# Second attention: shifted values in two buffers, head constants by DMA, two-part maxima, lags of 5, 7, 7 and 8 slots

## The chip, the cores and the metric

The kernel runs on one core of a Trainium2 chip. The metric is the device time of one execution in microseconds (us). The core has TensorE (PE in the rows; PEld is its weight load), VectorE (DVE), ScalarE (ACT), GpSimd (POOL) and SyncE (SP), each with an instruction queue of its own that is worked off in order, and 16 DMA engines. The engines share the on-chip memory SBUF; matmuls write to PSUM, which GpSimd does not use here.

## What is computed

A residual stream x of 4 x 1024 tokens and 128 features goes through six sublayers: a routed feed-forward layer, causal attention, the same feed-forward layer again, a second gated feed-forward layer, a second attention, and the gated layer again. The change touches the two attentions, the second one most:

```python
# second attention: 16 heads of 8 features, 4 batches, so 64 heads of 1024 x 1024 scores
S = jnp.einsum('bhnd,bhmd->bhnm', Q, K) / dh ** 0.5
W_tau = jax.nn.softmax(S, axis=-1)
W_sigma = 1.0 / ((1.0 + jnp.abs(S) / b_) ** 2 + t_ ** 2)
W_sigma = W_sigma / W_sigma.sum(axis=-1, keepdims=True)
f = 0.5 * (W_tau @ V) + 0.5 * (W_sigma @ V)      # per head
out = x + layernorm(f @ Wo.T + bo)
```

The first attention is a causal softmax attention over the same 64 heads.

## The kernel before

The program is a row of stages, each a block of five instruction streams that are written out by hand; semaphores order them. The stage that matters is `attend_both` (line 1671), the second attention.

**Tiling.** A head's scores are 8 strips of 128 keys (or queries) by 1024. Two strips are one *slot*, so a head is four slots and the stage has 256. Every engine's stream is a list of slots j; in slot j an engine works on several heads' pieces that lie some slots apart, the *lags*: the maxima of slot j, the absolute scores of slot j - LS, the softmax scores of slot j - LT, logarithm and exponential of slot j - LE, the weighting with the values of slot j - LP. Before, LS, LT, LE, LP are 6, 8, 8, 9.

**One slot of VectorE.** For each of its two strips: the row maximum of the scores in `pm` (L1964, into `mx`), then the absolute value of the scores in `pa` by clearing the sign bit (L1978, PSUM to `sg` in SBUF). Behind both stands one instruction (L1984) that turns the last 2 x 192 columns of the two strips into a * (a + c); its two tensor inputs are the same columns of `sg` in SBUF. GpSimd does the same for the first 2 x 832 columns (`CUT` = 832) in two instructions: `shifted` = a + c (L1759), then a * `shifted` (L1762). `shifted` is one buffer, so L1759 waits until the last L1762 is done (`sq_pool`).

**Once a head** come some short pieces. The eight maxima are turned to rows through TensorE, and VectorE splits their negatives into three bf16 parts (L1917, L1921, L1924, L1926, in three consecutive slots); three DMAs on SyncE send the parts into the operand stack `Q`. GpSimd copies the head's two constants (`parh`, L1748) and values (`Vh`, L1750); L1984 waits for `parh`. When a head's eight strips are weighted, ScalarE copies the sums from PSUM (`osb`, L1888), TensorE turns them, and VectorE divides and adds: reciprocal (L1939), softmax half times reciprocal (L1944, PSUM to `fw` in SBUF), other half times reciprocal (L1947, in place in PSUM), and the addition of the PSUM half and `fw` into `F`, which is the memory of `XNT` (L1951, in the next slot):

```python
nc.vector.tensor_tensor(F[...], o[:, :, 2:4, 0:DH], fw[...], ALU.add)
```

ScalarE's slot is exponential of a strip (L1881), logarithm of two strips (L1896), exponential of the second strip (L1881), exponential of two strips (L1900). `osb` stands between the first two of these.

**The first attention**, `attend_causal`, has 32 slots of two heads each. VectorE's maxima (L1657) share three PSUM buffers with the softmax scores. Its maxima are split in three parts too (L1618, L1622, L1625, L1627) and sent by six DMAs a slot (L1447).

Of the kernel before, what the change touches and what calls it, by code (L numbers as in the profile page):

```python
# [29 lines left out]
SPLIT = 3  # L30
PROD = SPLIT * SPLIT * DH
# [1299 lines left out]
def attend_causal(nc, tag, V, F, qd, kd, ident, stacks, cleared, masks):  # L1331
# [22 lines left out]
    with ExitStack() as ctx:  # L1354
# [6 lines left out]
        rows = m.sb("rows", [2 * TT, SPLIT, P], BF16)  # L1361
# [14 lines left out]
        ROW_LOADS = 16 * 2 * SPLIT  # L1376
# [26 lines left out]
        with nc.Block() as block:  # L1403
# [29 lines left out]
            def _(sp):  # L1433
# [8 lines left out]
                def send_rows(s, r):  # L1442
                    sp.wait_ge(rows_sb, s + 1)
                    for u in range(2):
                        for i in range(SPLIT):
# [25 lines left out]
            def _(pe):  # L1471
# [22 lines left out]
                def scores_tau(s, sm, j, y):  # L1494
# [8 lines left out]
                    for u in range(2):  # L1503
                        part = slice(HALF * u, HALF * u + PART_ROWS + SPLIT)
# [96 lines left out]
            def _(dve):  # L1601
# [8 lines left out]
                def part(s, it, j, n):  # L1610

                    top, rem = ptr[0:2 * TT, 0:P], ptr[0:2 * TT, P:2 * P]
# [6 lines left out]
                    else:  # L1619
                        dve.wait_ge(chain, 3 * s + n)  # L1620
                    if n == 1:
                        nc.vector.scalar_tensor_tensor(rem, top, -1.0, rows[:, 0, :], ALU.mult, ALU.subtract)\  # L1622
                            .then_inc(chain, 1)
                    if n == 2:
                        nc.vector.tensor_copy(rows[:, 1, :], rem).then_inc(chain, 1)  # L1625
                    if n == 3:
                        nc.vector.tensor_tensor(rows[:, 2, :], rem, rows[:, 1, :], ALU.subtract).then_inc(rows_sb, 1)  # L1627
# [19 lines left out]
                def body(it, j):  # L1647
                    sm, sr, so = at(it, j, 0), at(it, j, 1), at(it, j, LT + 1)
                    for y in range(NP):
# [10 lines left out]
                        if 3 <= y < 7 and sr is not None:  # L1660
                            part(sr, it, j, y - 3)
# [9 lines left out]
def attend_both(nc, tag, V, F, par, qd, kd, ident, stacks, cleared):  # L1671
# [8 lines left out]
    LS, LT, LE, LP = 6, 8, 8, 9  # L1680
    SC = DH ** -0.5
    CUT = 26 * T // 32
    with ExitStack() as ctx:
        m = Mem(nc, ctx, tag)
        Q, K = ([stack[:, r, :] for r in range(RING)] for stack in stacks)
        Vh = m.sb("Vh", [P, 2, TT, 32])
        parh = m.sb("parh", [P, RING, 2])
        mx = m.sb("mx", [P, 2, TT])
        rows = m.sb("rows", [TT, SPLIT, P], BF16)
        pt = [m.sb(f"pt{r}", [P, 2, T]) for r in range(4)]  # L1690
        sg = [m.sb(f"sg{r}", [P, 2, T]) for r in range(4)]
# [10 lines left out]
        stack_in = [m.sem(f"stack{r}") for r in range(RING)]  # L1702
        rows_in = [m.sem(f"rowsin{r}") for r in range(RING)]
# [29 lines left out]
        with nc.Block() as block:  # L1733

            @block.gpsimd
            def _(pool):
# [3 lines left out]
                def body(it, j):  # L1740
# [415 lines left out]
```

## Time and profile before

| | us |
|---|---|
| median of three runs | 3018.98 (3015.84 to 3020.03) |
| span of the profiled execution | 3051.4 |
| first attention in it, about | 279 to 745 |
| second attention in it, end of the first L1984 to end of the last | 1266.9 to 2763.5 |
| granted clock of TensorE in 1262 to 2775 | 0.99 of full speed |

The profiled execution has a span of 3051.4 us, 32.4 us (1.1%) above the median. Rows are read as follows: a group has its line in the kernel, engine, operation, output <- inputs, count, busy time in us and mean ns of one, and the idle time ahead of it with what ended it; a row of the timeline has its start and duration in us. VectorE's rows overlap a little: an instruction's row begins some 0.1 us before the row ahead of it ends when nothing holds it.

### The profile page before, as it was taken

How to read it: one execution, taken by the hardware profiler on the slowest of the kernel's cores; microseconds unless marked ns; L12 is line 12 of the kernel's file. 1: busy time of each engine (PE TensorE's matmuls, PEld its weight loads, DVE VectorE, ACT ScalarE, POOL GpSimd, SP SyncE). 2: the span in 40 equal slices, each digit the busy share in tenths (PEclk: the TensorE clock that was granted, in tenths of full speed). 3: DMA queues.
4: the chain of work that ended last, by engine and by line, in shares of the span. 5: the costliest groups of instructions: out<-in, count | busy, mean ns of one | idle time of the engine just before them, and what ended most of it. 6: DMA issues, size and time to landing. Idle time of an engine off the chain costs nothing. (4 is left out here: it accounts for less than half of the span.)

```text
span 3051.4 us, 61380 instructions
## 1 busy us (share of the span) xinstructions
PE 2463.0 (81%) x18614; PEld 1013.9 (33%) x18614; DVE 2491.2 (82%) x4239; ACT 2249.2 (74%) x2441; POOL 1975.4 (65%) x1364
## 2 busy tenths in 40 slices
PE   2645999998485995588888888888888888884798
PEld 2642333333383663122222222222222222222466
DVE  4566888885476667699999999999999999996765
ACT  4432777777363553399999999999999999994554
POOL 4420222222452661399999999999999999995365
PEclk9976999999596997699999999999999999997799
DMA  3213100100121002000000000000000000000000
GB/s 112 58 51 102 30 29 27 30 29 12 37 61 28 1 0 73 28 15 12 12 14 14 12 12 13 14 12 12 13 14 12 12 13 14 12 5 0 1 11 18
DMA packets 77122, 74.43 MB, mean 24 GB/s; under 512 B 16096, under 2 KB 57576, under 8 KB 76880
## 3 DMA queue, kind: packets, MB, share of 16 engines
q1 hardware_dynamic: 72720, 64.20, 7.1%
q0 software_dynamic: 4288, 8.82, 0.9%
q8 instruction: 58, 0.95, 0.1%
q14 instruction: 56, 0.46, 0.1%
HBM read 47.77 MB, written 24.42 MB: 24 GB/s over the span
## 5 line engine op out<-in xcount | busy, mean ns | idle before, releaser
L1762 POOL TENSOR_TENSOR a_sg<-a_sg,a_shifted 128x1664 f32<-128x1664 f32 x256 | 956.4, 3736 | 21.4
L1964 DVE TENSOR_REDUCE a_mx<-a_pm 128x1 f32<-128x1024 f32 x512 | 618.4, 1208 | 24.9 <-PE a_pm L1801 24.9
L1978 DVE TENSOR_SCALAR a_sg<-a_pa 128x1024 int32<-128x1024 int32 x512 | 614.3, 1200 | 4.4 <-PE a_pa L1801 4.4
L1881 ACT ACTIVATE a_pt<-a_pb 128x1024 f32<-128x1024 f32 x512 | 528.5, 1032 | 58.4 <-PE a_pb L1801 47.6
L1818 PE MATMUL a_po<-a_pt,a_Vh 128*32 128x512 f32 x2048 | 539.0, 605 | 2.4 <-ACT a_sg L1900 2.4
L1818 PE MATMUL a_po<-a_sg,a_Vh 128*32 128x512 f32 x2048 | 539.0, 605 | 0.0
L1896 ACT ACTIVATE a_sg<-a_sg,a_parh 128x2048 f32<-128x2048 f32 x256 | 515.9, 2015 | 0.1
L1759 POOL TENSOR_SCALAR a_shifted<-a_sg,a_parh 128x1664 f32<-128x1664 f32 x256 | 449.7, 1756 | 95.9 <-POOL a_sg L1762 49.9
L1900 ACT ACTIVATE a_sg<-a_sg 128x2048 f32<-128x2048 f32 x256 | 491.3, 1919 | 0.0
L1580 ACT ACTIVATE a_pt<-a_ring 128x1024 f32<-128x1024 f32 (+2 forms) x384 | 313.7, 846 | 165.6 <-PE a_ring L1507 162.3
L1801 PE MATMUL a_pm<-all_K,all_Q 96*128 96x512 bf16 x1024 | 317.5, 392 | 137.2 <-DVE a_mx L1964 122.1
L1657 DVE TENSOR_REDUCE a_mx<-a_ring 128x2 f32<-128x1024 f32 (+3 forms) x384 | 359.3, 955 | 75.5 <-PE a_ring L1490 51.3
L1801 PE MATMUL a_pa<-all_Q,all_K 96*128 96x512 bf16 x1024 | 311.1, 385 | 66.1 <-DVE a_sg L1978 65.8
L1415 POOL TENSOR_SCALAR_AFFINE_SELECT a_pt<-a_pt 128x256 f32<-128x256 f32 x256 | 104.1, 406 | 370.6 <-ACT a_pt L1580 370.3
L1801 PE MATMUL a_pb<-all_Q,all_K 128*128 128x512 bf16 x1024 | 307.1, 381 | 5.3 <-ACT a_pt L1881 5.0
L1984 DVE SCALAR_TENSOR_TENSOR a_sg<-a_sg,a_parh 128x384 f32<-128x384 f32 x256 | 208.5, 814 | 62.6 <-POOL a_parh L1748 55.7
L1801 PEld LDWEIGHTS a_pm<-all_K,all_Q 96*128 96x128 bf16 x1024 | 63.7, 98 | 532.0 <-DVE a_mx L1964 511.7
L1524 PE MATMUL a_po<-a_pt,a_Vh 128*32 128x384 f32 (+3 forms) x1920 | 190.7, 435 | 1.9 <-POOL a_pt L1415 1.8
L901 ACT ACTIVATE f_sg<-f_psg 128x512 f32<-128x512 f32 x176 | 104.5, 595 | 118.0 <-PE f_psg L860 118.0
L955 DVE TENSOR_TENSOR f_su<-f_psu,f_sg 128x512 f32<-128x512 f32 x144 | 98.7, 688 | 80.2 <-PE f_psu L860 73.9
L1507 PE MATMUL a_ring<-all_Q,all_K 51*128 51x512 bf16 (+2 forms) x768 | 131.9, 342 | 36.9 <-DVE a_mx L1657 31.6
L1801 PEld LDWEIGHTS a_pa<-all_Q,all_K 96*128 96x128 bf16 x1024 | 69.9, 97 | 269.1 <-DVE a_sg L1978 237.2
(272 smaller groups left out, 4603.7 us busy)
## 6 DMA issues: line engine op xcount, KB each, us to landing
all_Q<-q_parts SPq DMA_DIRECT2D x256, 48.0 KB
all_K<-k_parts SPq DMA_DIRECT2D x256, 48.0 KB
k_parts<-p_parts SPq DMA_DIRECT2D x16, 384.0 KB, 2.6
all_Q<-a_rows SPq DMA_DIRECT2D x384, 2.0 KB
e_recs<-routed_rows SPq DMA_DIRECT2D x70, 64.5 KB, 1.8
n_xn<-expert_rows SPq DMA_DIRECT2D x16, 256.0 KB, 4.6
q_parts<-p_parts SPq DMA_DIRECT2D x16, 192.0 KB, 2.3
q_parts<-p_parts SPq DMA_DIRECT2D x8, 384.0 KB, 2.6
```

What stands on the lines that cost most here:

```text
L1580: nc.scalar.activation(pt[n % 4][:, :, ga:gb, c * P:CH], of_weight(y)[:, :, 0:(gb - ga) * width].rearrange("p u (g n) -> p u g n", n=width ...
L1657: nc.vector.tensor_reduce(mx[:, j % 2, half, :, strip_at(t)], of_maximum(y)[:, :, 0:min(CH, (t + 1) * P - half * CH)], AX.X, ALU.max).then ...
L1759: nc.gpsimd.tensor_scalar(shifted[:], buf[:, :, 0:CUT], b2, 1.0, ALU.add, ALU.mult)\
L1762: nc.gpsimd.tensor_tensor(buf[:, :, 0:CUT], buf[:, :, 0:CUT], shifted[:], ALU.mult)\
L1801: last = nc.tensor.matmul(out[:, lo:lo + CH], lhsT[0:rows_, t * P:(t + 1) * P], rhs[0:rows_, lo:lo + CH], start=True, stop=True)
L1818: last = nc.tensor.matmul(po[32 * q:32 * q + 32, :], Vh[:, ((j - lag) // PER) % 2, t, :], wts[:, i, half * CH:(half + 1) * CH], start=(t = ...
L1881: nc.scalar.activation(pt[(j - LT) % 4][:, i, :], pb[:], ACT.Exp, scale=SC)\
L1896: nc.scalar.activation(buf[:], buf[:], ACT.Ln, bias=parh[:, ((j - LE) // PER) % RING, 1:2]).then_inc(ln_done, 1)
L1900: nc.scalar.activation(buf[:], buf[:], ACT.Exp, scale=-1.0).then_inc(sig_done, 1)
L1964: nc.vector.tensor_reduce(mx[:, (j // PER) % 2, t:t + 1], pm[:], AX.X, ALU.max)\
L1978: nc.vector.tensor_scalar(sg[(j - LS) % 4][:, i, :].bitcast(I32), pa[:].bitcast(I32), SIGN_OFF, None, ALU.bitwise_and).then_inc(abs_done, 1)
L1984: nc.vector.scalar_tensor_tensor(buf[:, :, CUT:T], buf[:, :, CUT:T], parh[:, ((j - LS) // PER) % RING, 0:1], buf[:, :, CUT:T], ALU.add, AL ...
```

## The change

In both attentions the negated maxima are split in two bf16 parts instead of three (`MAX_PARTS`), so two short VectorE instructions and one row DMA (first attention: two) go for each group of maxima.

In the second attention moreover:

- `shifted` is two buffers, laid into a weight buffer that is no longer needed; GpSimd's addition of a slot waits for the multiplication of the slot before the last one (`s - 1`);
- `CUT` is 816 instead of 832: GpSimd takes 2 x 816 columns, VectorE 2 x 208;
- the head's constants and values come by two DMAs on SyncE, a head ahead, into rings of four; GpSimd's two copies go, and the waits are for those DMAs (`head_in`);
- the lags are 5, 7, 7, 8;
- ScalarE's copy `osb` stands behind the logarithm;
- a head's output is three VectorE instructions: reciprocal, one multiplication of both halves from PSUM into a larger `fw`, and an addition whose two inputs are both in `fw`. All three stand in one slot.

```diff
-    LS, LT, LE, LP = 6, 8, 8, 9
+    LS, LT, LE, LP = 5, 7, 7, 8
-    CUT = 26 * T // 32
+    CUT = 51 * T // 64
-        fw = m.sb("fw", [P, 4, 2, DH])
+        fw = m.sb("fw", [P, 4, 4, DH])
...
-                    if (j - LS) % PER == 0:
-                        if some(h, 2):
-                            pool.wait_ge(pv_done, TT * (h - 1))
-                        nc.gpsimd.tensor_copy(parh[:, ((j - LS) // PER) % RING, :], par[:, h, :])\
-                            .then_inc(par_ready, 1)
-                        nc.gpsimd.tensor_copy(Vh[:, ((j - LS) // PER) % 2, :, 0:DH + 1], V[:, h, :, :])\
-                            .then_inc(vh_ready, 1)
-                    buf = sg[(j - LS) % 4]
-                    if some(s):
-                        pool.wait_ge(sq_pool, s)
-                    pool.wait_ge(par_ready, h + 1)
+                    buf, sums = sg[(j - LS) % 4], shifted[(j - LS) % 2]
+                    if some(s, 2):
+                        pool.wait_ge(sq_pool, s - 1)
+                    if (j - LS) % PER == 0:
+                        pool.wait_ge(head_in[ring(j, LS)], HEAD_LOADS * rounds(it, j, LS))
...
+                def load_head(h, r, wait):
+                    if wait:
+                        sp.wait_ge(pv_done, TT * (h - RING) + TT)
+                    sp.dma_start(Vh[:, r, 0:WIDE], V[:, h].rearrange("p t d -> p (t d)")).then_inc(head_in[r], 16)
+                    sp.dma_start(parh[:, r, :], par[:, h, :]).then_inc(head_in[r], 16)
...
                     if n == 1:
                         dve.wait_ge(rz_done, h + 1)
                         if some(h):
                             dve.wait_ge(f_done, h)
-                        nc.vector.tensor_tensor(fw[:], o[:, :, 0:2, 0:DH], scale[:, :, 0:2], ALU.mult)\
-                            .then_inc(weighed, 1)
+                        nc.vector.tensor_tensor(fw[:], o[:, :, :, 0:DH], scale, ALU.mult).then_inc(weighed, 1)
                     if n == 2:
-                        nc.vector.tensor_tensor(o[:, :, 2:4, 0:DH], o[:, :, 2:4, 0:DH], scale[:, :, 2:4], ALU.mult)\
-                            .then_inc(weighed, 1)
-                    if n == 3:
-                        dve.wait_ge(weighed, 2 * h + 2)
-                        nc.vector.tensor_tensor(F[:, :, h, :].rearrange("p (s c) d -> p s c d", s=2),
-                                                o[:, :, 2:4, 0:DH].rearrange("p c s d -> p s c d"),
-                                                fw[:].rearrange("p c s d -> p s c d"), ALU.add)\
-                            .then_inc(f_done, 1)
+                        dve.wait_ge(weighed, h + 1)
+                        tau, sigma = (fw[:, :, 2 * k:2 * k + 2].rearrange("p c s d -> p s c d") for k in range(2))
+                        nc.vector.tensor_tensor(F[:, :, h, :].rearrange("p (s c) d -> p s c d", s=2), tau, sigma,
+                                                ALU.add).then_inc(f_done, 1)
```

VectorE's order where the first head's output is formed, before (names: `a_sg` absolute scores, `a_parh` head constants, `all_XNT` the memory of `F`; ISA and branch rows belong to the loop that begins there):

```order
L1944 TENSOR_TENSOR a_fw<-a_ptr,a_rz 128x64
L1978 TENSOR_SCALAR a_sg<-a_pa 128x1024
L1984 SCALAR_TENSOR_TENSOR a_sg<-a_sg,a_parh 128x2x192
L1947 TENSOR_TENSOR a_ptr<-a_ptr,a_rz 128x4x2x8
L1723 UNCONDITIONAL_BRANCH
L1723 ISA
L1963 ISA
L1964 TENSOR_REDUCE a_mx<-a_pm 128x1
L1950 ISA
L1951 ISA
L1951 TENSOR_TENSOR all_XNT<-a_ptr,a_fw 128x8x8
```

The same place on VectorE in the changed kernel:

```order
L1947 RECIPROCAL a_rz<-a_ptr 128x16
L1978 TENSOR_SCALAR a_sg<-a_pa 128x1024
L1967 TENSOR_REDUCE a_mx<-a_pm 128x1
L1952 TENSOR_TENSOR a_fw<-a_ptr,a_rz 128x128
L1978 TENSOR_SCALAR a_sg<-a_pa 128x1024
L1985 SCALAR_TENSOR_TENSOR a_sg<-a_sg,a_parh 128x2x208
L1956 TENSOR_TENSOR all_XNT<-a_fw 128x8x8
```

The addition has moved up from behind the next slot's first maximum to the place directly behind the slot's square, and reads `a_fw` alone.

GpSimd's order at the beginning of the stage, before:

```order
L1737 MEMSET a_Vh 128x512
L1748 COPY a_parh<-all_par 128x2
L1750 COPY a_Vh<-all_V 128x8x9
L1759 TENSOR_SCALAR a_shifted<-a_sg,a_parh 128x1664
L1762 TENSOR_TENSOR a_sg<-a_sg,a_shifted 128x2x832
```

And in the changed kernel, where `all_f0w` is the memory of the two `shifted` buffers:

```order
L1744 MEMSET a_Vh 128x4x23
L1758 TENSOR_SCALAR all_f0w<-a_sg,a_parh 128x1632
L1761 TENSOR_TENSOR a_sg<-a_sg,all_f0w 128x2x816
L1758 TENSOR_SCALAR all_f0w<-a_sg,a_parh 128x1632
L1761 TENSOR_TENSOR a_sg<-a_sg,all_f0w 128x2x816
```

The two copies, which before stand ahead of the addition in every fourth slot, are gone; the stream is addition and multiplication in turn.

## Rows read from the trace of the kernel before

**Rows 1.** Second attention: length, busy PE, PEld, DVE, ACT, POOL (xcount), clock, DMA, GB/s.

```profile
1262.00:2775.00 1513.00, 1332.79 (x7455) 342.07 (x7455) 1435.25 (x1773) 1464.06 (x1087) 1425.85 (x638) 0.99 0.04 12
```

**Rows 2.** Timeline of GpSimd: start, us, line, operation, [idle before <- releaser].

```profile
2013.58 3.74 POOL L1762 TENSOR_TENSOR a_sg<-a_sg,a_shifted 128x1664 f32<-128x1664 f32 x1
2017.28 0.17 POOL L1748 COPY a_parh<-all_par 128x2 f32 x1
...
2017.71 1.98 POOL L1759 TENSOR_SCALAR a_shifted<-a_sg,a_parh 128x1664 f32<-128x1664 f32 x1
2019.78 3.75 POOL L1762 TENSOR_TENSOR a_sg<-a_sg,a_shifted 128x1664 f32<-128x1664 f32 x1
2023.78 1.68 POOL L1759 TENSOR_SCALAR a_shifted<-a_sg,a_parh 128x1664 f32<-128x1664 f32 x1 [0.26 <-POOL a_sg L1762]
2025.54 3.73 POOL L1762 TENSOR_TENSOR a_sg<-a_sg,a_shifted 128x1664 f32<-128x1664 f32 x1
```

**Rows 3.** Timeline of VectorE in the same stretch.

```profile
2017.56 0.62 DVE L1984 SCALAR_TENSOR_TENSOR a_sg<-a_sg,a_parh 128x384 f32<-128x384 f32 x1 [0.86 <-POOL a_parh L1748]
...
2022.97 0.97 DVE L1984 SCALAR_TENSOR_TENSOR a_sg<-a_sg,a_parh 128x384 f32<-128x384 f32 x1
2023.86 0.22 DVE L1947 TENSOR_TENSOR a_ptr<-a_ptr,a_rz 128x64 f32<-128x64 f32 x1
2024.00 1.21 DVE L1964 TENSOR_REDUCE a_mx<-a_pm 128x1 f32<-128x1024 f32 x1
2025.13 0.21 DVE L1951 TENSOR_TENSOR all_XNT<-a_ptr,a_fw 128x64 f32 x1
2025.26 1.21 DVE L1978 TENSOR_SCALAR a_sg<-a_pa 128x1024 int32<-128x1024 int32 x1
...
2028.76 0.93 DVE L1984 SCALAR_TENSOR_TENSOR a_sg<-a_sg,a_parh 128x384 f32<-128x384 f32 x1
```

**Rows 4.** Groups by line in the second attention.

```profile
L1762 POOL TENSOR_TENSOR a_sg<-a_sg,a_shifted 128x1664 f32<-128x1664 f32 x256 | 956.4, 3736 | 21.4
...
L1888 ACT ACTIVATE a_osb<-a_po 128x512 f32<-128x512 f32 x63 | 37.7, 598 | 25.1 <-PE a_po L1818 25.1
...
L1926 DVE TENSOR_TENSOR a_rows<-a_ptr,a_rows 8x128 bf16<-8x128 f32 x64 | 17.2, 269 | 0.0
```

**Rows 5.** Timeline behind the second attention (`project_out`): VectorE and GpSimd together.

```profile
2811.76 2.32 DVE L1251 TENSOR_TENSOR o_t<-o_rs 128x8 f32<-128x8 f32 x1
2814.11 2.26 DVE L1252 TENSOR_TENSOR o_t<-o_t,o_ve 128x8 f32<-128x8 f32 x1
...
2810.79 3.27 POOL L1216 TENSOR_TENSOR o_y<-o_y,all_lw 128x1024 f32<-128x1024 f32 x1 [2.96 <-DVE o_y L1256]
2814.02 2.33 POOL L1212 TENSOR_TENSOR all_X<-all_X,all_lb 128x1024 f32<-128x1024 f32 x1
```

**Rows 6.** Timeline of `ln_transposed`, eight instructions on either engine, and eight with GpSimd idle.

```profile
1160.23 3.06 DVE L156 TENSOR_SCALAR n_xn<-all_X,n_mv,n_rstd 128x128 f32<-128x128 f32 x8
...
1160.66 3.37 POOL L178 TENSOR_TENSOR all_X<-all_X,n_xn 128x128 f32<-128x128 f32 x8 [15.98 <-DVE n_xn L156]
...
2829.80 2.13 DVE L156 TENSOR_SCALAR n_xn<-all_X,n_mv,n_rstd 128x128 f32<-128x128 f32 x8
```

**Rows 7.** Timeline of VectorE at the beginning of the second attention, before any absolute value.

```profile
1258.99 1.23 DVE L1964 TENSOR_REDUCE a_mx<-a_pm 128x1 f32<-128x1024 f32 x1 [0.94 <-PE a_pm L1801]
...
1261.35 1.23 DVE L1964 TENSOR_REDUCE a_mx<-a_pm 128x1 f32<-128x1024 f32 x1 [0.94 <-PE a_pm L1801]
```

**Rows 8.** Timeline of the first attention: one wait at its beginning, then its steady part.

```profile
302.42 0.40 PE L1485 MATMUL a_ring<-all_K,all_Q 48*128 48x256 bf16 x2 [3.18 <-DMA all_Q<-a_rows]
...
511.15 0.27 DVE L1625 CAST a_rows<-a_ptr 16x128 bf16<-16x128 f32 x1
511.56 0.96 DVE L1657 TENSOR_REDUCE a_mx<-a_ring 128x2 f32<-128x768 f32 x1
...
511.24 0.28 PE L1490 MATMUL a_ring<-a_step,a_unit 64*128 64x128 bf16 x4
```

More of the change, by code:

```diff
@@ L30 @@
 SPLIT = 3
+MAX_PARTS = 2
 PROD = SPLIT * SPLIT * DH
@@ L1444, in send_rows @@
                     for u in range(2):
-                        for i in range(SPLIT):
+                        for i in range(MAX_PARTS):
                             row = HALF * u + PART_ROWS + i
@@ L1619, in part @@
                     else:
[L1620 to L1625, printed above, removed]
-                    if n == 3:
-                        nc.vector.tensor_tensor(rows[:, 2, :], rem, rows[:, 1, :], ALU.subtract).then_inc(rows_sb, 1)
+                        dve.wait_ge(chain, s + 1)
+                        nc.vector.scalar_tensor_tensor(rows[:, 1, :], top, -1.0, rows[:, 0, :], ALU.mult, ALU.subtract)\
+                            .then_inc(rows_sb, 1)
                 def output(s, n):
@@ L1659, in body @@
                                                     AX.X, ALU.max).then_inc(max_red, 1)
-                        if 3 <= y < 7 and sr is not None:
+                        if 3 <= y < 3 + MAX_PARTS and sr is not None:
                             part(sr, it, j, y - 3)
@@ L1685, in attend_both @@
         Q, K = ([stack[:, r, :] for r in range(RING)] for stack in stacks)
-        Vh = m.sb("Vh", [P, 2, TT, 32])
+        Vh = m.sb("Vh", [P, RING, WIDE - DH - 1 + 32])
         parh = m.sb("parh", [P, RING, 2])
         mx = m.sb("mx", [P, 2, TT])
-        rows = m.sb("rows", [TT, SPLIT, P], BF16)
+        rows = m.sb("rows", [TT, MAX_PARTS, P], BF16)
         pt = [m.sb(f"pt{r}", [P, 2, T]) for r in range(4)]
         sg = [m.sb(f"sg{r}", [P, 2, T]) for r in range(4)]
-        shifted = m.sb("shifted", [P, 2, CUT])
+        shifted = [scratch[:, 4 * CUT * r:4 * CUT * (r + 1)].bitcast(F32).rearrange("p (i n) -> p i n", i=2)
+                   for r in range(2)]
         osb = m.sb("osb", [P, CH])
         rz = m.sb("rz", [P, 4, 4])
-        fw = m.sb("fw", [P, 4, 2, DH])
+        fw = m.sb("fw", [P, 4, 4, DH])
         pm = m.ps("pm", [P, T])
@@ L1702, in attend_both @@
         stack_in = [m.sem(f"stack{r}") for r in range(RING)]
+        head_in = [m.sem(f"headin{r}") for r in range(RING)]
         rows_in = [m.sem(f"rowsin{r}") for r in range(RING)]
@@ L1882, in body @@
                                 .then_inc(tau_exp, 1)
+                        if se is not None:
+                            buf = sg[(j - LE) % 4]
+                            if i == 0:
+                                if (j - LE) % PER == 0:
+                                    act.wait_ge(head_in[ring(j, LE)], HEAD_LOADS * rounds(it, j, LE))
+                                act.wait_ge(sq_pool, se + 1)
+                                act.wait_ge(sq_dve, se + 1)
+                                nc.scalar.activation(buf[:], buf[:], ACT.Ln,
+                                                     bias=parh[:, ring(j, LE), 1:2]).then_inc(ln_done, 1)
+                            else:
+                                act.wait_ge(ln_done, se + 1)
+                                nc.scalar.activation(buf[:], buf[:], ACT.Exp, scale=-1.0).then_inc(sig_done, 1)
                         if i == 0 and so is not None and (j - LP - 1) % PER == PER - 1:
```

91 lines of the change are left out of this document (40 added, 51 removed).

## The prediction

> **What bounds the kernel now.** I read three views, and the reader can follow in that order. First the busy times of the second attention, half of the kernel: DVE, ACT and POOL are each busy for 94 to 97% of it [rows 1]. That looks like three bounds at once, so the timelines must say who waits for whom.
>
> On POOL, the multiplication L1762 and the addition L1759 alternate with next to no idle time. From L1762 to L1762 it is 25.54 - 19.78 = 5.76 us in an ordinary slot, and 19.78 - 13.58 = 6.20 in the one slot of a head that holds the two copies [rows 2]. A head is 3 x 5.76 + 6.20 = 23.48 us.
>
> On DVE, look at L1984, the one instruction of a slot that reads two tensors from SBUF. It takes 0.62 us at 2017.56, with no L1762 in flight, but 0.97 at 2022.97 and 0.93 at 2028.76 [rows 3]. L1762 ends at 19.78 + 3.75 = 2023.53, and L1984 ends at 2023.94, 0.41 later; the next pair gives 2029.27 and 2029.69, 0.42 later [rows 2, 3]. So L1984 waits until L1762 is done, then needs 0.42. Going the other way, L1759 is held by L1984: wherever it is issued (2017.71 behind an unhindered L1984, 2023.78 beside a hindered one) it ends 1.51 to 1.52 us after L1984's end: 2019.69 - 2018.18, 2025.46 - 2023.94 [rows 2, 3]. DVE's two-input square and POOL take turns.
>
> A slot, counted between ends of L1984, is thus 1.52 (L1759) + 0.08 (gap) + 3.74 (L1762) [rows 4] + 0.42 = 5.76. POOL and this square set the time; DVE's remaining spare time sits inside the lengthened L1984 and in a wait of 0.86 once a head for `parh` [rows 3].
>
> **The change, part by part.** *Smaller CUT.* 32 of 1664 columns leave POOL: L1762 3.74 to 3.67, L1759 1.52 to 1.49; L1984 gets 32 of 384 more, 0.42 to 0.45. A slot becomes 1.49 + 0.08 + 3.67 + 0.45 = 5.69, a gain of 0.07.
>
> *Two `shifted` buffers.* They remove POOL's gap of 0.26 ahead of L1759 [rows 2]. But L1759 ends 1.52 after L1984 whether it was issued early or late, so the gap only covered DVE's 0.42. I take nothing for it; bounds 0 and 0.26 a slot.
>
> *Copies off POOL.* The slot of 6.20 becomes an ordinary one: 0.44 a head. The DMAs that replace them are issued by SP for the next head, four slots (23 us) before use, so they are hidden; uncovered they would cost a wait like the 0.86, at most.
>
> *Short DVE pieces.* Two part instructions a head go (0.27 each [rows 4], 0.2 between starts), one output instruction goes (0.13 between starts, 2025.13 to 2025.26 [rows 3]), one grows from 64 to 128 columns. Does this reach the end? DVE's own chain behind an L1984 is -0.08 (the next row starts before the end), 4.63 (four PSUM instructions: 28.76 - 24.00 less L1951's 0.13 [rows 3]) and 0.65 (L1984, unhindered): 5.20, plus at most 0.40 of short pieces in one slot: 5.60. POOL's 5.69 is longer, so this saving only lengthens the wait in L1984: nothing.
>
> The Trainium skill ("VectorE: DVE Perf Modes", section "Rules for kernel authors") advises to "Minimize op *count*, not sems"; by that alone this is the gain of a rival below; these rows don't support it, since DVE waits for POOL in most slots.
>
> *The moved addition, the term that decides.* Before, L1951 had one input in PSUM and took 0.21 with POOL busy [rows 3]. Its successor reads both inputs from `fw` in SBUF and stands directly behind L1984, just when L1759 is pending. What a short two-input instruction costs there, the trace shows elsewhere: L1251, 8 columns wide, took 2.32 us and ended at 2814.08, with L1216 ending at 2814.06; L1252, issued 0.09 after L1212 began, took 2.26 and ended 0.02 after it [rows 5]. And who goes first if both are pending? Where eight instructions of each engine compete, DVE's take 3.06 us instead of 2.13 with POOL idle, and POOL's eight take 3.37, 0.42 each: they alternate [rows 6]. L1984 has just had its turn, so POOL's addition is next, and the moved one waits to its end: 1.49 + about 0.09 after L1984's end. Behind it are queued the next slot's maximum and absolute values, and TensorE waits for those. That slot is 1.50 + 4.63 + 0.65 = 6.78 instead of 5.69. POOL then idles about a microsecond, since its next addition needs the absolute values.
>
> The Trainium skill ("SBUF — State Buffer", section "Who interferes with whom") says a DVE instruction with two SBUF inputs contends with a GpSimd instruction that reads SBUF, and whoever issues first holds the shared port for the whole instruction. [rows 5] agree for an instruction of 8 columns; the rule is silent on who follows when both wait, which I take from [rows 6].
>
> *Lags.* One slot less without absolute values at the beginning: two maxima at 1261.35 - 1258.99 = 2.36 [rows 7]: 4.7 us less.
>
> *ScalarE's copy.* It waited 25.1 us in 63 heads for TensorE [rows 4]; ACT is not the bound, so nothing. It now comes behind the logarithm; the strip that needs `osb` free stands behind three more score products on TensorE.
>
> *First attention.* Two short DVE instructions a slot go, but the maximum behind the conversion at 511.15 starts at 511.56, just behind TensorE's product (511.24 + 0.28 = 511.52) [rows 8]: nothing in the steady part; if DVE set the pace, 32 x 0.4 = 13 us, the bound. At the beginning TensorE waits 3.18 for the rows [rows 8], which come earlier with fewer DMAs: 3 us less.
>
> *Sum.* A head is 3 x 5.69 + 6.78 = 23.85 against 23.48: the addition costs 1.09, the other edits give back 0.72. The stage has 255 intervals; before, they took 1496.6 us (1266.9 to 2763.5, ends of the first and last L1984, from the table). Sixty-one additions fall while maxima still run: 61 x 6.78 + 194 x 5.69 = 1517.4, so +20.8. With -4.7 and -3 it is +13: span 3064, and against the median, which lies 32 us under the profiled span, 3019 + 13 = 3032.
>
> **Rivals.** *The addition isn't held* (its 64 columns slip in before POOL's). Every slot is then 5.69: 255 x 5.69 = 1451, -45.6, in all -53: 2966. A head would be 22.76, near what ACT needs (1464 of 1513 busy), so at best that. For it: the instruction is short, and issued 0.1 before L1984 ends. Against: [rows 5, 6].
>
> *DVE's instruction count decides.* A head gives back 0.2 + 0.2 + 0.13 - 0.07 (larger `fw`) - 4 x 0.03 (wider L1984) = 0.34, 22 us in 64 heads; the first attention gives 13, the two beginnings 7.7: 2976. Against: the waits in L1984.
>
> *POOL gets two turns.* The gap between L1759 and L1762 is only 0.08; if the addition misses it, it waits 3.75 more: 61 x 3.75 = 229 more, 3261. Or L1759, now without its gap, goes ahead of the waiting L1984: L1984 then ends 1.6 + 0.45 behind L1762, such a slot is 7.3, the one after it DVE's 5.3, 6.3 on average against 1496.6 / 255 = 5.87: 255 x 0.43 = 110 slower, 3130. Against: L1251 got its turn although L1212 was already issued (2814.02) [rows 5].
>
> *The change doesn't shorten POOL at all.* Without the 0.07 of CUT my sum is +31: 3050, the upper end of my own case.
>
> **How the numbers follow.** The forecast, the addition held once, has 0.82; not held 0.08; count decides 0.04; two turns 0.06. Within the forecast, 1.58 for the hold may be 1.3 to 1.7 (-17 to +7 us over 61), and the first attention may give up to 13: 3005 to 3052, centre 3032. That range holds some 0.78 of the whole; the rivals lie outside it. A measurement of this kernel can tell some 0.2% (6 us) from no change. Slower than 3025: 0.69 (0.63 from the forecast, all of two turns); within 3013 to 3025: 0.16; faster 0.15 (0.12 from the two faster rivals).
>
> **What would show it.** In the changed trace the addition into `all_XNT` should take about 1.65 us instead of 0.21, in 61 of 64 heads, ending just behind POOL's addition; L1985's wait for `parh` is gone; ends of L1985 are 5.69 apart in three slots and 6.78 in the fourth, and POOL idles once a head. If the addition stays at 0.2, a head near 22.8 and 2966 follow. If three slots are not near 5.69, my chain of turns is wrong.

## The result, and the profile after

The changed kernel takes 2972.7 us (2970.2 to 2973.7), against 3019.4 us for the kernel before on the same chip: a ratio of 0.9846, 95% interval 0.9832 to 0.986. It is faster by 46.7 us, where 3032 us and "slower" were forecast. 2972.7 lies near two of the rivals, "the addition isn't held" (2966) and "VectorE's count decides" (2976); the time alone doesn't tell them apart, the intervals between the squares do.

The profiled execution after has a span of 2970.4 us. The span before (3051.4) is 81 us longer, and 36 of these lie in stretches that the change doesn't touch: the first attention begins at 279.0 us before and 258.8 after, and from its last score product to the second attention's first it is 479.2 us before and 463.5 after. So the two traces are compared stage by stage. Busy times of the second attention (length, busy PE, PEld, DVE, ACT, POOL with counts, granted clock, DMA share, GB/s), the answer to [rows 1]:

```profile
1226.00:2690.00 1464.00, 1316.51 (x7300) 346.75 (x7431) 1444.24 (x1580) 1446.41 (x1085) 1440.21 (x512) 1.00 0.05 14
```

GpSimd in the stretch that answers to [rows 2] (start, duration, engine, line, operation):

```profile
2007.69 2.01 POOL L1758 TENSOR_SCALAR all_f0w<-a_sg,a_parh 128x1632 f32<-128x1632 f32 x1
2009.79 3.68 POOL L1761 TENSOR_TENSOR a_sg<-a_sg,all_f0w 128x1632 f32<-128x1632 f32 x1
2013.45 1.96 POOL L1758 TENSOR_SCALAR all_f0w<-a_sg,a_parh 128x1632 f32<-128x1632 f32 x1
2015.49 3.66 POOL L1761 TENSOR_TENSOR a_sg<-a_sg,all_f0w 128x1632 f32<-128x1632 f32 x1
```

VectorE in the same stretch, as [rows 3] before:

```profile
2007.32 0.84 DVE L1985 SCALAR_TENSOR_TENSOR a_sg<-a_sg,a_parh 128x416 f32<-128x416 f32 x1
2008.08 0.21 DVE L1956 TENSOR_TENSOR all_XNT<-a_fw 128x64 f32 x1
2008.22 1.21 DVE L1967 TENSOR_REDUCE a_mx<-a_pm 128x1 f32<-128x1024 f32 x1
...
2012.86 1.06 DVE L1985 SCALAR_TENSOR_TENSOR a_sg<-a_sg,a_parh 128x416 f32<-128x416 f32 x1
...
2018.48 1.13 DVE L1985 SCALAR_TENSOR_TENSOR a_sg<-a_sg,a_parh 128x416 f32<-128x416 f32 x1
```

The square ends at 2008.16, 13.92 and 19.61: 5.76 and 5.69 us apart. Between the first two lies the moved addition, L1956, and it takes 0.21 us, not 1.65. GpSimd's L1758 has been standing since 2007.69, and yet the addition, issued at 2008.08, goes first; L1758 ends at 2009.70, 1.54 after the square instead of 1.49 (15.41 - 13.92). So the price of the addition is 0.05 us on GpSimd, not 1.09. This holds for 63 of 64 heads. The last one stands by itself in the drain, where L1761 (to 2684.00 + 3.68 = 2687.68) was already running, and there it is held to that end (VectorE's two rows, then GpSimd's):

```profile
2685.70 0.29 DVE L1952 TENSOR_TENSOR a_fw<-a_ptr,a_rz 128x128 f32<-128x128 f32 x1
2686.02 1.74 DVE L1956 TENSOR_TENSOR all_XNT<-a_fw 128x64 f32<-128x64 f32 x1
...
2684.00 3.68 POOL L1761 TENSOR_TENSOR a_sg<-a_sg,all_f0w 128x1632 f32<-128x1632 f32 x1
```

Groups of the second attention, as [rows 4] (busy, mean ns | idle ahead):

```profile
L1761 POOL TENSOR_TENSOR a_sg<-a_sg,all_f0w 128x1632 f32<-128x1632 f32 x256 | 940.7, 3675 | 21.3
...
L1913 ACT ACTIVATE a_osb<-a_po 128x512 f32<-128x512 f32 x64 | 39.5, 617 | 2.1 <-PE a_po L1831 2.1
```

Measured between the ends of the squares (medians over the heads), the four slots of a head took 5.75, 5.75, 5.77 and 6.19 us before and take 5.70, 5.76, 5.69 and 5.71 after; a whole head took 23.47 and takes 22.86. First to last square, 1496.6 us became 1457.2 (-39.4). From TensorE's first product for a maximum to the end of the first square it is 30.2 us instead of 34.9 (-4.7). The first attention, from its first score product to the end of its last, takes 472.7 instead of 473.8 (-1.1). From the last square to the next stage's first product it is 16.1 instead of 15.4 (+0.7). That is -44.5 of the -46.7; the rest isn't assigned to a stage.

### The profile page after: what moved, and what is told of

Read it like the earlier page. It is cut to its first block and busy times, and to the rows that moved or that the text cites. A ratio compares the mean times of both kernels' runs of the same rounds, so it can differ in the third digit from the quotient of the medians.

```text
span 2970.4 us, 60006 instructions
## 1 busy us (share of the span) xinstructions
PE 2445.4 (82%) x18487; PEld 1018.8 (34%) x18614; DVE 2491.1 (84%) x3983; ACT 2234.4 (75%) x2441; POOL 1992.1 (67%) x1236
## 5 line engine op out<-in xcount | busy, mean ns | idle before, releaser
L1761 POOL TENSOR_TENSOR a_sg<-a_sg,all_f0w 128x1632 f32<-128x1632 f32 x256 | 940.7, 3675 | 21.3
L1758 POOL TENSOR_SCALAR all_f0w<-a_sg,a_parh 128x1632 f32<-128x1632 f32 x256 | 506.7, 1979 | 37.4 <-DVE a_sg L1978 37.3
L1813 PE MATMUL a_pa<-all_Q,all_K 96*128 96x512 bf16 x1024 | 311.1, 385 | 30.2 <-DVE a_sg L1978 18.4
L1813 PE MATMUL a_pb<-all_Q,all_K 128*128 128x512 bf16 x897 | 279.0, 380 | 14.5 <-ACT a_pt L1894 7.2
L1985 DVE SCALAR_TENSOR_TENSOR a_sg<-a_sg,a_parh 128x416 f32<-128x416 f32 x256 | 247.7, 968 | 10.7
L1508 PE MATMUL a_ring<-all_Q,all_K 50*128 50x512 bf16 (+2 forms) x768 | 132.0, 342 | 38.1 <-DVE a_mx L1653 32.8
L1486 PE MATMUL a_ring<-all_K,all_Q 48*128 48x512 bf16 (+3 forms) x768 | 133.1, 344 | 28.2 <-DMA a_unit<-in_unit_dram 21.6
```

Of the source, the lines that this page charges most:

```text
L1758: nc.gpsimd.tensor_scalar(sums, buf[:, :, 0:CUT], b2, 1.0, ALU.add, ALU.mult)\
L1761: nc.gpsimd.tensor_tensor(buf[:, :, 0:CUT], buf[:, :, 0:CUT], sums, ALU.mult)\
L1813: last = nc.tensor.matmul(out[:, lo:lo + CH], lhsT[0:rows_, t * P:(t + 1) * P], rhs[0:rows_, lo:lo + CH], start=True, stop=True)
L1985: nc.vector.scalar_tensor_tensor(buf[:, :, CUT:T], buf[:, :, CUT:T], parh[:, ring(j, LS), 0:1], buf[:, :, CUT:T], ALU.add, ALU.mult).then_ ...
```

## Experiments

Every kernel below is the changed one (2972.7 us) with one edit; the kernel before stood at 3020 to 3022 us beside them. The first four ask why the addition isn't held. `spare` is a scratch tile in SBUF and `filled` a semaphore that nobody waits for; the diffs leave out declarations and changed arguments.

**A wait for the square.** The addition waits for the square's semaphore, which moves its issue from 0.08 us before the square's end to 0.14 after it.

```diff
                     if n == 2:
+                        dve.wait_ge(sq_dve, sq)
                         dve.wait_ge(weighed, h + 1)
```

> The addition into F waits, with a semaphore, until the slot's square (L1985) is done, so it is issued some 0.05 us behind the square's end instead of 0.08 ahead of it. Theory 'no gap' (an instruction that is issued before the square has let go follows it at once, and POOL's waiting addition comes third): with a gap POOL gets its turn, the addition takes about 1.5 us in 61 of 64 heads, that slot is 6.8 us instead of 5.76, some 65 us more than the changed kernel: about 3036. Rival 'POOL's one-input addition doesn't hold a short instruction': it stays at 0.21 us, and the time within 5 us of 2973.

Measured: 3040.5 us, ratio to before 1.0058 (1.0042 to 1.0075). VectorE's timeline in this kernel (start, duration, as above):

```profile
2019.52 0.84 DVE L1986 SCALAR_TENSOR_TENSOR a_sg<-a_sg,a_parh 128x416 f32<-128x416 f32 x1
2020.50 1.42 DVE L1957 TENSOR_TENSOR all_XNT<-a_fw 128x64 f32 x1
```

The addition is recorded at 1.42 us, and that slot takes 6.78 us, the very slot of the prediction; the others stay at 5.70. So GpSimd's one-input addition does hold the moved one, once it gets its turn.

**A gap without a wait.** Instead of the semaphore, an instruction of 64 columns that reads only PSUM.

```diff
+                    if (j - LP - 3) % PER == PER - 1 and at(it, j, LP + 3) is not None:
+                        nc.vector.tensor_scalar(spare[:], ptr[:, 0:64], 1.0, None, ALU.mult).then_inc(filled, 1)
                     output(it, j, 2, LP + 3)
```

> One short VectorE instruction that reads PSUM only (64 columns, 0.2 us, its result is not used) stands between the square and the addition. Theory 'no gap': the addition is issued about 0.05 us behind the square's end, finds POOL at work, takes about 1.5 us, time about 3036. Rival 'POOL's one-input addition doesn't hold a short instruction': 0.21 us, about 2973 to 2980.

Measured: 3041.5 us. VectorE's timeline:

```profile
2020.98 0.83 DVE L1987 SCALAR_TENSOR_TENSOR a_sg<-a_sg,a_parh 128x416 f32<-128x416 f32 x1
2021.73 0.21 DVE L1992 TENSOR_SCALAR a_spare<-a_ptr 128x64 f32<-128x64 f32 x1
2021.87 1.51 DVE L1958 TENSOR_TENSOR all_XNT<-a_fw 128x64 f32 x1
```

It isn't the semaphore: issued 0.06 us after the square's end (2021.81) instead of 0.08 before it, the addition loses the turn.

**One maximum later.** The addition stands behind the next slot's first maximum, as before the change.

```diff
                         if i == 0:
+                            output(it, j, 2, LP + 4)
                             negated(it, j, 1, 2)
...
                     negated(it, j, 0, 1)
-                    output(it, j, 2, LP + 3)
```

> The addition stands behind the next slot's first maximum, about 1.05 us behind the square's end, while POOL's one-input addition runs until 1.49 behind it. Theory 'no gap' and the prediction's turns: it is held to POOL's end and takes 0.5 to 0.6 us; the slot's chain on VectorE is then about 5.65, still under POOL's 5.69, so the time stays within 6 us of 2973. Rival 'POOL's one-input addition doesn't hold it': 0.21 us, same time.

Measured: 2972.6 us. VectorE's timeline behind a square that ended at 2008.24:

```profile
2008.16 1.21 DVE L1967 TENSOR_REDUCE a_mx<-a_pm 128x1 f32<-128x1024 f32 x1
2009.29 0.51 DVE L1956 TENSOR_TENSOR all_XNT<-a_fw 128x64 f32 x1
```

It takes 0.51 us instead of 0.21 and ends 0.07 behind GpSimd's addition (2007.77 + 1.96 = 2009.73); that hold of 0.3 is hidden. Where the addition stands is worth nothing, provided that it isn't held for long.

**Three additions in a row.**

```diff
                                                 ALU.add).then_inc(f_done, 1)
+                        for k in range(2):
+                            nc.vector.tensor_tensor(spare[:, k], tau, sigma, ALU.add).then_inc(filled, 1)
```

> The addition is made three times in a row, twice into a tile that is not used. Theory 'no gap': all three follow the square at once with 0.13 us between starts, POOL's addition ends 0.27 us later in that slot: 61 x 0.27 = 16 us more, about 2989. Rival 'one goes ahead, then POOL': the second takes about 1.5 us, the slot is about 6.9, 70 us more, about 3043. Rival 'POOL isn't held at all': POOL's end doesn't move, 2973.

Measured: 3063.1 us. The first is recorded at 0.21 us in the steady heads, the second and third at 1.70 together, in VectorE's timeline:

```profile
2008.43 0.83 DVE L1989 SCALAR_TENSOR_TENSOR a_sg<-a_sg,a_parh 128x416 f32<-128x416 f32 x1
2009.19 0.21 DVE L1958 TENSOR_TENSOR all_XNT<-a_fw 128x64 f32 x1
2009.32 1.70 DVE L1961 TENSOR_TENSOR a_spare<-a_fw 128x64 f32<-128x64 f32 x2
```

The second is issued 0.08 us before the first ends, as closely as the first behind the square, and still GpSimd goes ahead of it. "No gap" can't be the whole reason. The time lies 20 us above the nearest expectation (3043); TensorE's granted clock in 1300 to 2600 us is 0.97 of full speed here, which comes up again below.

**Undoing parts of the change.** Four kernels put one part back each. The two-part maxima and the place of ScalarE's copy weren't put back by themselves.

```diff
-    CUT = 51 * T // 64
+    CUT = 26 * T // 32
```

> The changed kernel with the split of the square put back to 26/32 (1664 columns a strip pair on GpSimd, 384 on VectorE) and all else as changed. By the sum on record the slot is set by GpSimd's chain, and 32 columns more on it cost 0.07 us a slot: 5.76 against 5.69, 255 slots, so 2973 + 18 = 2991 us. If GpSimd's two operations had stopped being the chain after the change (ScalarE's 22.5 us a head are near), it would stay within 4 us of 2973; if VectorE decided, 64 columns fewer there would make it faster than 2973.

Measured: 2987.2 us, +14.4; ordinary slots 5.75 against 5.70. GpSimd's chain sets the slot, and fewer columns on VectorE make the kernel slower, so VectorE's own work isn't the bound.

The head's constants and values copied by GpSimd, into the rings of four (waits changed to match):

```diff
+                        nc.gpsimd.tensor_copy(parh[:, ring(j, LS), :], par[:, h, :]).then_inc(par_ready, 1)
+                        nc.gpsimd.tensor_copy(Vh[:, ring(j, LS), 0:WIDE], V[:, h].rearrange("p t d -> p (t d)"))\
+                            .then_inc(vh_ready, 1)
...
-                    sp.dma_start(Vh[:, r, 0:WIDE], V[:, h].rearrange("p t d -> p (t d)")).then_inc(head_in[r], 16)
-                    sp.dma_start(parh[:, r, :], par[:, h, :]).then_inc(head_in[r], 16)
```

> The changed kernel with the constants and the values of a head copied by GpSimd again, at the head's first slot as before, instead of by DMA. By the sum on record a head's first slot grows by 0.44 us (6.13 against 5.69) and the others stay: 64 x 0.44 = 28 us, so 3001 us. If the copies fit beside VectorE's square, 2973 to 2980.

Measured: 3001.0 us, +28.3; the head's first slot is 6.14, the rest 5.70 and 5.76. GpSimd's timeline at such a slot, where the addition starts 0.39 us behind the multiplication (17.36 to 17.75):

```profile
2017.30 0.19 POOL L1757 COPY a_parh<-all_par 128x2 f32 x1
2017.42 0.25 POOL L1758 COPY a_Vh<-all_V 128x72 f32 x1
2017.75 1.99 POOL L1764 TENSOR_SCALAR all_f0w<-a_sg,a_parh 128x1632 f32<-128x1632 f32 x1
```

One buffer for the shifted values:

```diff
-                    buf, sums = sg[(j - LS) % 4], shifted[(j - LS) % 2]
-                    if some(s, 2):
-                        pool.wait_ge(sq_pool, s - 1)
+                    buf, sums = sg[(j - LS) % 4], shifted[0]
+                    if some(s):
+                        pool.wait_ge(sq_pool, s)
```

> The changed kernel with one buffer for the shifted values instead of two, and GpSimd's wait for its own square of the slot before put back. By the sum on record the second buffer is worth nothing: the addition on GpSimd recorded its start 0.25 us earlier with it, but still ended 1.49 us after VectorE's square, so 2973 us within 5. The rival: the 0.25 us between GpSimd's two slots were on the path, 0.03 to 0.25 us a slot, 2980 to 3036 us.

Measured: 2973.7 us, no difference. The gap of 0.25 us is back, and the addition still ends 1.49 us after the square (2003.97 to 2005.46). GpSimd's timeline, then VectorE's:

```profile
2003.77 1.69 POOL L1758 TENSOR_SCALAR all_f0w<-a_sg,a_parh 128x1632 f32<-128x1632 f32 x1 [0.25 <-POOL a_sg L1761]
```

```profile
2003.22 0.75 DVE L1985 SCALAR_TENSOR_TENSOR a_sg<-a_sg,a_parh 128x416 f32<-128x416 f32 x1
```

And the lags:

```diff
-    LS, LT, LE, LP = 5, 7, 7, 8
+    LS, LT, LE, LP = 6, 8, 8, 9
```

> The changed kernel with the lags put back to 6, 8, 8 and 9 slots. By the sum on record the first square comes 4.7 us later (35.0 after the first maximum against 30.3), and nothing in the steady slots depends on it: 2973 + 5 = 2978 us. If a shorter lag had tightened a ring (values waiting for the products, rows for the exponentials), undoing it would make the slots shorter and the time 2973 or less.

Measured: 2980.2 us, +7.5, of which the trace shows 4.5 between the first product for a maximum and the first square (34.8 against 30.2) and nothing in the slots; the other 3 aren't assigned.

**What goes ahead behind the square?** Each of the next kernels puts one instruction between the square and the output's addition, both inputs in SBUF; 4, 144, 288 and 504 columns of addition, and 64 columns of the square's own kind.

```diff
+                        nc.vector.tensor_tensor(spare[:], fw[:, 0, 0, 0:4], fw[:, 0, 2, 0:4], ALU.add).then_inc(filled, 1)
                         nc.vector.tensor_tensor(F[...], tau, sigma, ALU.add).then_inc(f_done, 1)
```

> The changed kernel with an addition of 4 columns (both inputs in SBUF) put between VectorE's square and the output's addition of 64. The run with three additions showed the first one recorded at 0.21 us and the second, also issued 0.08 us before the end of its predecessor, held for 1.56 us. Two readings: (1) just one instruction goes ahead of the waiting GpSimd, whatever its length: then the small one takes that place and the output's addition is recorded at about 1.4 us, the fourth slot of a head grows by 1.1 us, and the time is 2973 + 66 = 3039 us; (2) GpSimd takes its turn a fixed short time after the square, which an addition of 64 columns does not fill but two of them do: then both go ahead, the output's addition is recorded at 0.2 us, and the time is 2973 to 2980 us.

Measured: 3041.1 us; one goes ahead, the output's addition doesn't, though just 4 columns stand ahead of it. VectorE's timeline, then GpSimd's:

```profile
2019.62 0.82 DVE L1988 SCALAR_TENSOR_TENSOR a_sg<-a_sg,a_parh 128x416 f32<-128x416 f32 x1
2020.37 0.15 DVE L1958 TENSOR_TENSOR a_spare<-a_fw 128x4 f32<-128x4 f32 x1
2020.44 1.57 DVE L1959 TENSOR_TENSOR all_XNT<-a_fw 128x64 f32 x1
```

```profile
2019.98 1.96 POOL L1760 TENSOR_SCALAR all_f0w<-a_sg,a_parh 128x1632 f32<-128x1632 f32 x1
2022.02 3.65 POOL L1763 TENSOR_TENSOR a_sg<-a_sg,all_f0w 128x1632 f32<-128x1632 f32 x1
2026.71 2.01 POOL L1760 TENSOR_SCALAR all_f0w<-a_sg,a_parh 128x1632 f32<-128x1632 f32 x1 [1.04 <-DVE a_sg L1981]
```

The last row is the idle microsecond of GpSimd that the prediction spoke of. With longer additions, made from the values `V` (k heads of 72 columns):

```diff
+                        some_v = V[:, 0:k].rearrange("p h t d -> p (h t d)")
+                        nc.vector.tensor_tensor(spare[:], some_v, some_v, ALU.add).then_inc(filled, 1)
```

288 columns, 144 columns and 504 columns:

> The changed kernel with an addition of 288 columns (both inputs in SBUF) put between VectorE's square and the output's addition. So far the instruction directly behind the square went ahead of the waiting GpSimd, and the one directly behind a short one (64 columns, 4 columns) did not. Reading one: just one instruction goes ahead, whatever its length. Then the long one goes ahead (GpSimd later by about 0.25 us), the output's addition is held and recorded at about 1.4 us, the fourth slot is about 7.0 us, and the time is 2973 + 61 x 1.3 = 3052 us. Reading two: an instruction goes ahead if its predecessor ran long enough for it to stand ready when the predecessor's reads are over; the square and 288 columns are long, 64 columns are not. Then both go ahead, the output's addition is recorded at about 0.2 us, the fourth slot is 5.69 + 0.4 us, and the time is 2973 + 61 x 0.35 = 2994 us.

> The same with 144 columns in place of 288. Reading one (just one): the output's addition is held, about 3045 us. Reading two (the predecessor's length): it depends on where the length begins to suffice; the output's addition at 0.2 us and about 2983 us if 144 columns are long enough, at 1.4 us and 3045 us if not.

> The changed kernel with an addition of 504 columns (both inputs in SBUF), longer than the square itself, between the square and the output's addition. With 288 columns there the output's addition was held for 1.56 us. If the length of the predecessor decides, and 384 columns suffice (a square of 384 columns did let its follower ahead), the output's addition goes ahead here and is recorded at about 0.2 us: a fourth slot of about 6.3 us, 3010 us. If one instruction only goes ahead, it is held as before: a fourth slot of about 7.3 us, some 3085 us.

Measured: 3073.5, 3085.9 and 3109.8 us. The long one always goes ahead, the output's addition is always held for 1.56 us. VectorE's timeline with 504 columns:

```profile
2004.97 0.83 DVE L1989 SCALAR_TENSOR_TENSOR a_sg<-a_sg,a_parh 128x416 f32<-128x416 f32 x1
2005.72 0.67 DVE L1959 TENSOR_TENSOR a_spare<-all_V 128x504 f32<-128x504 f32 x1
2006.32 1.56 DVE L1960 TENSOR_TENSOR all_XNT<-a_fw 128x64 f32 x1
```

The times lie 20 to 40 us above the expectations. In these runs TensorE's granted clock between 1300 and 2600 us is 0.93 to 0.96 of full speed, where it is 1.00 with 4 columns. Busy times with 4 columns, then with 144 in two parts and in one short stretch (columns as in the first fence):

```profile
1300.00:2600.00 1300.00, 1132.02 (x6360) 297.65 (x6360) 1289.82 (x1415) 1239.10 (x925) 1224.25 (x435) 1.00 0.05 14
```

```profile
1300.00:1600.00 300.00, 259.53 (x1426) 68.26 (x1446) 295.43 (x324) 282.47 (x212) 281.80 (x100) 0.98 0.05 15
1600.00:2600.00 1000.00, 882.57 (x4652) 232.69 (x4734) 959.14 (x1051) 920.14 (x689) 916.16 (x325) 0.93 0.05 13
1646.50:1652.00 5.50, 5.28 (x17) 1.32 (x17) 4.06 (x5) 2.82 (x2) 3.79 (x2) 0.50 0.04 13
```

In the short stretch the clock is at half speed (1.2 of 2.4 GHz), behind 2.10 us in which TensorE waited for VectorE. In the first part, at 0.98, a head takes 24.16 us on average and VectorE waits 2.2 us in all for TensorE; in the second, at 0.93, a head takes 24.75 and VectorE waits 33.7. So the lower clock goes with 0.59 us a head, some 28 us over the 48 heads from 1600 us on, of an excess of 41.

So either one instruction only may go ahead, or it matters of which kind the two are. The square in two halves, then an instruction of the square's kind behind the whole square, then a short square:

```diff
-                        nc.vector.scalar_tensor_tensor(buf[:, :, CUT:T], buf[:, :, CUT:T],
-                                                       parh[:, ring(j, LS), 0:1], buf[:, :, CUT:T],
-                                                       ALU.add, ALU.mult).then_inc(sq_dve, 1)
+                        for i in range(2):
+                            nc.vector.scalar_tensor_tensor(buf[:, i, CUT:T], buf[:, i, CUT:T],
+                                                           parh[:, ring(j, LS), 0:1], buf[:, i, CUT:T],
+                                                           ALU.add, ALU.mult).then_inc((filled, sq_dve)[i], 1)
```

> The changed kernel with VectorE's square made as two instructions of 208 columns, one for each strip, instead of one of 416; the output's addition follows the second. Reading one (just one goes ahead): the second half takes that place in every slot, the output's addition is held for about 1.4 us once a head, the fourth slot is about 6.8 us, 3042 us. Reading two (the predecessor's length): both halves and the addition go ahead, the slots stay within 0.1 us of 5.69, 2973 to 2995 us.

Measured: 3536.7 us, far from both readings (the clock in 1300 to 2600 us is 0.89). The first half ends 0.43 us after its issue, the second is held by GpSimd's addition to its end, so the pair takes 2.15 us; then the output's addition is held by the multiplication, which was issued 0.06 us ahead of it. VectorE and GpSimd in one timeline:

```profile
2021.97 2.15 DVE L1987 SCALAR_TENSOR_TENSOR a_sg<-a_sg,a_parh 128x208 f32<-128x208 f32 x2
2022.10 1.79 POOL L1759 TENSOR_SCALAR all_f0w<-a_sg,a_parh 128x1632 f32<-128x1632 f32 x1 [1.49 <-DVE a_sg L1979]
...
2023.98 3.63 POOL L1762 TENSOR_TENSOR a_sg<-a_sg,all_f0w 128x1632 f32<-128x1632 f32 x1
2024.04 3.65 DVE L1957 TENSOR_TENSOR all_XNT<-a_fw 128x64 f32 x1
```

The instruction of the square's kind:

```diff
+                        nc.vector.scalar_tensor_tensor(spare[:], fw[:, :, 0:2, :].rearrange("p c s d -> p c (s d)"),
+                                                       parh[:, ring(j, LS), 0:1],
+                                                       fw[:, :, 2:4, :].rearrange("p c s d -> p c (s d)"),
+                                                       ALU.add, ALU.mult).then_inc(filled, 1)
```

> The changed kernel with an instruction of the square's own kind (two inputs in SBUF and a constant a partition, 64 columns) between the square and the output's addition. In the run with the square in two halves the second half did not go ahead of GpSimd. If the kind of the follower decides, this instruction is held (about 1.5 us), and the addition behind it has the next turn or waits for GpSimd's multiplication, 3045 us or far more. If not, it goes ahead (0.2 us) and the output's addition behind it is held (1.56 us), about 3050 us.

Measured: 3084.4 us, some 35 above the nearest expectations, at a clock of 0.94. VectorE's timeline, then GpSimd's:

```profile
2011.47 0.82 DVE L1991 SCALAR_TENSOR_TENSOR a_sg<-a_sg,a_parh 128x416 f32<-128x416 f32 x1
2012.22 1.64 DVE L1958 SCALAR_TENSOR_TENSOR a_spare<-a_fw,a_parh 128x64 f32<-128x64 f32 x1
2013.78 0.21 DVE L1962 TENSOR_TENSOR all_XNT<-a_fw 128x64 f32 x1
```

```profile
2011.82 1.96 POOL L1760 TENSOR_SCALAR all_f0w<-a_sg,a_parh 128x1632 f32<-128x1632 f32 x1
2013.87 3.65 POOL L1763 TENSOR_TENSOR a_sg<-a_sg,all_f0w 128x1632 f32<-128x1632 f32 x1
```

Same place, same width as the addition that goes ahead, but held. So the kind decides here (it includes the constant a partition that only the square's kind reads), and "just one goes ahead" falls too. The reverse pair, a TENSOR_TENSOR and then an instruction of the square's kind, wasn't tried. The short square, of 128 columns:

```diff
-    CUT = 51 * T // 64
+    CUT = 60 * T // 64
```

> The changed kernel with the split at 60/64, so that VectorE's square has 128 columns instead of 416 and GpSimd 1920 instead of 1632; the order of instructions is that of the changed kernel. GpSimd's chain makes a slot 6.20 us. If the square's length decides who is next, the output's addition behind this short square is held for about 1.8 us and the fourth slot is some 6.8 us: about 3135 us. If what counts is that the square itself had waited for GpSimd's multiplication, the addition goes ahead (0.2 us) and the time is about 3100 us.

Measured: 3112.0 us, all slots 6.23 to 6.30 (6.20 expected, at a clock of 1.00); the addition goes ahead behind a short square as well, in VectorE's timeline:

```profile
2005.44 1.40 DVE L1985 SCALAR_TENSOR_TENSOR a_sg<-a_sg,a_parh 128x128 f32<-128x128 f32 x1
2006.77 0.21 DVE L1956 TENSOR_TENSOR all_XNT<-a_fw 128x64 f32 x1
```

**Further along.** GpSimd sets the slot, so more of the square can go to VectorE: `CUT` at 50, 49 and 48 sixty-fourths.

> The changed kernel with the split moved one step further, 50/64 (1600 columns a strip pair on GpSimd, 448 on VectorE). Putting it back had cost 0.056 us a slot (5.694 to 5.750), so GpSimd's chain is to fall to 5.64 us a slot: 2973 - 14 = 2959 us, if GpSimd still sets the slot. If ScalarE already sets it (22.5 us of its own work a head, against 22.86 that a head takes), 2965 to 2973; if VectorE does, above 2973.

> The same split at 49/64 (1568 on GpSimd, 480 on VectorE). GpSimd's chain alone would give 5.58 us a slot and 2944 us. ScalarE's own work of 22.5 us a head is 5.62 a slot, so it takes over: 2973 - 61 x (22.86 - 22.5) = 2951 us. If VectorE's square, longer by 0.07 us than in the changed kernel, comes onto the path in the slots with output pieces, 2955 to 2965.

> The same split at 48/64 (1536 on GpSimd, 512 on VectorE). GpSimd's chain alone would give 5.53 us a slot and 2930 us; with ScalarE as the bound it stays where 49/64 is, about 2951 us; if VectorE is the bound by then it is slower than 49/64.

Measured: 2963.9, 2953.5 and 2955.0 us; ratios to before 0.9806 (0.979 to 0.9822), 0.9772 (0.9756 to 0.9789) and 0.9779 (0.976 to 0.9799). The last two can't be told apart. From 49 on nothing more is to be had: a head takes 22.54 us on average in both, and ScalarE is busy for all of it. Busy times of 1300 to 2600 us in the changed kernel, then with 49 (ACT is the fourth, 1288.79 and 1300.00):

```profile
1300.00:2600.00 1300.00, 1175.68 (x6541) 311.03 (x6655) 1290.35 (x1421) 1288.79 (x968) 1281.00 (x456) 1.00 0.05 15
```

```profile
1300.00:2600.00 1300.00, 1186.65 (x6633) 303.90 (x6740) 1288.91 (x1444) 1300.00 (x982) 1275.68 (x463) 1.00 0.05 15
```

So 49/64 is a better split than 51/64, 19 us faster by the medians.

## Why the prediction was wrong

One term failed, the one that the prediction called deciding; a small one, the first attention, was mis-sized.

- *The moved addition*: wrong. The step that failed is "L1984 has just had its turn, so POOL's addition is next, and the moved one waits to its end". The measured slot is 5.76, not 6.78: 61 heads x 1.02 = 62 us. The price of a hold was right: 6.78 in the runs with a wait or a gap, whose 3040.5 and 3041.5 us lie in the predicted range. The order was taken from [rows 6], where alike instructions follow each other (a TENSOR_SCALAR behind a TENSOR_SCALAR), and the hold from [rows 5], where a TENSOR_TENSOR stands by itself beside GpSimd. Neither shows a TENSOR_TENSOR directly behind a SCALAR_TENSOR_TENSOR. The rival had the right argument ("short, and issued 0.1 before L1984 ends") only in part: the length doesn't matter (4 to 504 columns went ahead), nor is an early issue enough.
- *Smaller CUT*: right; 5.69 forecast, 5.69 to 5.71 in the slots without the addition, and putting it back costs 14.4 us (0.07 x 255 = 18 by the working).
- *Two buffers*: right, worth nothing (2973.7 without the second).
- *Copies off GpSimd*: right, 0.44 x 64 = 28; 28.3 measured.
- *Short VectorE pieces*: they don't reach the end, as predicted. No run undoes them alone; what speaks for it is the split, where columns given to VectorE made the kernel faster down to 49/64.
- *Lags*: right, -4.7 of 4.7.
- *ScalarE's copy*: its wait went from 25.1 us [rows 4] to 2.1, and ScalarE isn't the bound: nothing, as predicted, though no run undoes it alone. But ScalarE's reserve, some 0.4 us a head, is the next bound.
- *First attention*: mis-sized, -1.1 instead of -3; the wait of 3.18 us at its beginning [rows 8] is gone, but not all of it came through.

The sum without the hold was -53 (2966). With 5.76 in the slot of the addition (61 x 0.065 = 4) and -1.1 for -3 it is -47, beside the measured -46.7. The rival of VectorE's count (2976) came near by chance: it has 0.34 us a head and 13 in the first attention, where the trace shows 0.62 and 1.1.

## What to carry to other kernels

Where VectorE and GpSimd take turns, price an instruction with two SBUF inputs by what stands directly ahead of it in its queue, kinds included: an order read from pairs of other kinds is weak evidence, and gets a wide range. A TENSOR_TENSOR directly behind a SCALAR_TENSOR_TENSOR was nearly free here; the same behind a wait, a short PSUM instruction or another TENSOR_TENSOR cost 1.1 us of the slot. And before the whole sum hangs on such a term, price the kernel once with it and once without: every other large term here was right, and the sign hung on that one.

## What the runs showed of the hardware

With GpSimd's one-tensor addition already issued and waiting, behind a VectorE instruction with two SBUF inputs:

| ahead, behind it | what happened |
|---|---|
| SCALAR_TENSOR_TENSOR of 128 to 512 columns, then TENSOR_TENSOR of 64; the same of 416, then TENSOR_TENSOR of 4 to 504 | goes ahead of GpSimd, in 0.15 to 0.67 us |
| SCALAR_TENSOR_TENSOR, then TENSOR_TENSOR of 64 issued 0.06 or 0.14 us after its end (a short PSUM instruction or a wait between) | held, 1.51 and 1.42 us |
| SCALAR_TENSOR_TENSOR, then SCALAR_TENSOR_TENSOR | held, 1.64 us (64 columns); 208 too |
| TENSOR_TENSOR of 4 to 504, then TENSOR_TENSOR | held, 1.56 us |

GpSimd's addition ends 1.49 us after a SCALAR_TENSOR_TENSOR (2013.78 - 2012.29 in the run with two of them) and 1.41 after a TENSOR_TENSOR that went ahead (2009.70 - 2008.29 in the changed kernel; 2021.94 - 2020.52 with 4 columns). So its turn seems to begin 0.08 us later behind the square, time enough for a TENSOR_TENSOR to slip in; that is argued from these differences, not shown. One pair doesn't fit the table: behind the second half of the divided square the TENSOR_TENSOR was held for 3.65 us. There the waiting GpSimd instruction was the multiplication, with two tensor inputs, issued 0.06 us ahead of the TENSOR_TENSOR. In the run with two of the square's kind it was issued 0.09 behind the TENSOR_TENSOR (2013.87 against 2013.78), and that one took 0.21 us. Whether the kind of GpSimd's instruction or this order is the reason wasn't tried.

The Trainium skill ("SBUF — State Buffer", section "Who interferes with whom") says "Issue order, not op shape, decides who blocks." For a GpSimd instruction that is already running the trace agrees (1.74 us behind L1761 in the drain). Among waiting ones it doesn't: the moved addition was issued 0.39 us after GpSimd's (2008.08 against 2007.69) and went first, and the kind of the two VectorE instructions decided. The Trainium skill ("VectorE: DVE Perf Modes", section "The DRAIN you can't avoid") also reports eight VectorE copies in a row, where a semaphore after each cost nothing extra. No run here repeats that with GpSimd idle; with GpSimd waiting, one wait a head on the square's semaphore cost 68 us (3040.5 against 2972.7).
